# Multiplying ones where TensorE would wait, from a layer's second score pass to the first expert product

## The chip, the cores and the metric

The kernel runs on the 8 cores of one Trainium2 chip. Each core takes one of the 8 batch rows and reads every weight for itself; the cores exchange nothing. The metric is the device time in microseconds of the slowest core, from one launch. The median of three runs before the change is 482.2 us.

## The reference, cut to what matters

The model has two layers. Each has a cross attention of 100 queries over 722 keys (16 heads of 32) and a feed-forward part; the first feed-forward is a ternary one, the second a mixture of 8 experts. The change lies in the second attention, whose temperature comes from statistics of the scores, and in the routing ahead of the experts:

```python
scores = qk / math.sqrt(dk)                      # 16 heads, 100 x 722
mean_sim = scores.mean(axis=(-2, -1))
max_sim = scores.max(axis=-1).mean(axis=-1)
entropy_proxy = jnp.var(softmax(scores), axis=-1, ddof=1).mean(axis=-1)
t = jnp.exp(jnp.clip(mlp([mean_sim, max_sim, entropy_proxy]), LOG_T_MIN, LOG_T_MAX))
attn = softmax(qk / (2.0 * t)) ; out = attn @ V ; x = x + tanh(g) * (out @ Wo.T + bo)
# mixture: x is (8, 100, 512), 8 experts, k = 24 rows for each
affinity = softmax(x @ gate_w.T).T
gating, idx = top_k(affinity, k)
h = silu(x_in @ w_gate) * (x_in @ w_up) ;  x_e = h @ w_down
out = zeros.at[idx].add(gating * x_e)
```

## The kernel before, in words

There are two blocks, `trunk_stage` and `mixture_stage`, with a barrier of all engines between them. In each block every engine has its own list of instructions, written out by hand, and semaphores order the lists against each other. An engine works through its list in order.

Weights come in pieces of 1 MB. SyncE issues their transfers into 22 slots for the 96 expert pieces (`ORDER`, `MOE_SLOTS`). The trunk gives slots free one after another; the last ones are given free when all key and value units are done (`kv_mm`) and at the block's end. From the 23rd piece on a transfer is issued when an expert product has used a slot (`w_used`, in `product`).

The stretch that the change touches runs in this order:

1. **The second maxima phase** (`for h in range(NH)`, the score matmul of L627). For each head TensorE multiplies 32 rows of keys with the queries, two halves of 361 columns, into one of `SETS` = 4 pairs of banks; a half shows as two passes in the profile, so a head has four. VectorE takes the maximum (L985), ScalarE the exponentials with that maximum (L793), and the squares of these are summed by VectorE (L976, 11 heads) or ScalarE (L787, 5 heads). Head h waits until the exponentials of head h - 4 are done (`first_exp`), since it writes into the same banks. The four heads of a group lie on four different groups of 32 rows of the array.
2. **The temperature**: transposes of the maxima (L216, `transpose_tops`), the products of the last value unit (`unit(V1 + 5)`, L489) between three small MLP products (L636 to L645), then VectorE's scaling.
3. **Eight rounds of attention** (`scores`, L235 and L241; `exponentials`, L249; `weigh`, L266) with four projections (L283), and VectorE's residual.
4. **The mixture's head**: VectorE's norm, transposes (L1111), gate logits (L1116), softmax, transpose (L1119), top 24 on VectorE, transpose back (L1121), ranks (L1124), gather (L1128), and then the first expert product (L1144).

Of the kernel before, what the change touches and what calls it, by code (L numbers as in the profile page):

```python
# [6 lines left out]
F32R = mybir.dt.float32r  # L7
# [7 lines left out]
P = 128  # L15
NCORES = 8
NQ, D, NK = 100, 512, 722
NH, DH = 16, 32
# [6 lines left out]
BANK = 512  # L25
# [52 lines left out]
class Mem:  # L78
# [11 lines left out]
    def ps(self, name, shape, dt=F32):  # L90
        return self.ctx.enter_context(self.nc.psum_tensor(f"{self.tag}_{name}", shape, dt))

    def sem(self, name):
        self.sems.append(self.nc.alloc_semaphore(f"{self.tag}_{name}"))
        return self.sems[-1]
# [30 lines left out]

class State:
    pass


class Norm:
# [156 lines left out]
def trunk_stage(nc, S, A):  # L288

    with ExitStack() as ctx:  # L290
# [3 lines left out]
        big = m.ps("big", [P, 8, BANK])  # L294
# [19 lines left out]
        def arrived(kind, n):  # L314
# [13 lines left out]
        score1_mm, max1_ready, first_exp, square_act, square_dve, stat_ready, h1_mm, h1_act, h2_mm, h2_act, t_mm, clip_ready, inv_ready, mlp_ready, tops_out = (  # L328
            sem(n) for n in ("score1_mm", "max1_ready", "first_exp", "square_act", "square_dve", "stat_ready", "h1_mm", "h1_act", "h2_mm", "h2_act", "t_mm",
                             "clip_ready", "inv_ready", "mlp_ready", "tops_out"))  # L330
        SETS = NE_BUF = 4
# [8 lines left out]
        def head_banks(h):  # L340
            return big[:, 2 * (h % SETS):2 * (h % SETS) + 2, :]
# [6 lines left out]
        def unit_bank(u):  # L348
            return big[:, u if u < V0 else 6 + u % 2, :]

        def unit_left(u):

            if u < V0:
                return (k_act, FIRST_KEYS_ACT.index(u) + 1) if u in FIRST_KEYS_ACT else (k_dve, FIRST_KEYS_DVE.index(u) + 1)
            if UNITS[u][0] == "K":
                return k_act, len(FIRST_KEYS_ACT) + u - K1 + 1
            return v_act, u - V0 + 1 if u < K1 else KC + u - V1 + 1
# [16 lines left out]
        with nc.Block() as block:  # L374
# [95 lines left out]
            def _(pe):  # L470
                def unit(u, first=0, end=UNIT_MM):

                    kind, layer, g = UNITS[u]
                    if first == 0:
                        pe.wait_ge(*unit_left(u - 2))
                    bank = unit_bank(u)
                    w = W[0 if kind == "K" else 1]
                    before = W_BEFORE[2 * layer + (kind == "V")]
                    for k in range(first, end):
                        if g == 0 and k in (0, UNIT_MM // 2):  # L480
                            pe.wait_ge(w_rest, before + (2 if k else 1))
                        i, (sw, sc) = k // len(SPLIT), SPLIT[k % len(SPLIT)]
                        start, stop = k == 0, k == UNIT_MM - 1
                        if kind == "K":
                            o, cols = g // 2, UNIT_COLS[g % 2]
                            last = nc.tensor.matmul(bank[:, 0:cols.stop - cols.start], w[:, sw, i * D + o * P:i * D + (o + 1) * P], ctxT[:, sc, i, cols],  # L486
                                                    start=start, stop=stop)
                        else:
                            last = nc.tensor.matmul(bank[0:SIZES[g], :], ctxT[:, sc, i, g * P:g * P + SIZES[g]], w[:, sw, i * D:(i + 1) * D],  # L489
                                                    start=start, stop=stop)  # L490
                    if end == UNIT_MM:
                        if u in SUM_UNITS:
                            last = sum_partitions(SUM_UNITS[u], bank)
                        last.then_inc(kv_mm, 1)

                def sum_partitions(n, bank):

                    pe.wait_ge(part_sum, n + 1)
                    return nc.tensor.matmul(bank[:, SUM_AT:SUM_AT + 1], S.ones[:], S.abs_sum[:, n:n + 1], start=True, stop=True, skip_group_check=True)


                for i in range(DC):
                    for n, (sw, sc) in enumerate(((0, 0), (1, 0), (0, 1))):
# [7 lines left out]
                        for u in range(V0):  # L511
                            o, cols = u // 2, UNIT_COLS[u % 2]
                            last = nc.tensor.matmul(unit_bank(u)[:, 0:cols.stop - cols.start], W[0][:, sw, i * D + o * P:i * D + (o + 1) * P], ctxT[:, sc, i, cols],  # L513
                                                    start=(i == 0 and n == 0), stop=(i == DC - 1 and n == 2))
# [67 lines left out]
                for n in range(NPC):  # L582
                    if n >= 2:
                        pe.wait_ge(h_part, n - 1)
                    for k in range(2):
                        for c in range(DC):
                            last = nc.tensor.matmul(gu[0:NQ, 2 * (n % 2) + k, :], S.xqT[:, c, :], tern[:, k, c, n * BANK:(n + 1) * BANK],
                                                    start=(c == 0), stop=(c == DC - 1))
# [14 lines left out]
                for n in range(NPC):  # L603
# [3 lines left out]
                    for t in range(4):  # L607
                        last = nc.tensor.matmul(ffn_y[0:NQ, :], S.hqT[:, 4 * n + t, :], tern[:, 2, n, t * D:(t + 1) * D],
                                                start=(n == 0 and t == 0), stop=(n == NPC - 1 and t == 3))
# [10 lines left out]
                for h in range(NH):  # L620
                    c, r = h // HPC, DH * (h % HPC)
                    if h == 3:
                        pe.wait_ge(*unit_left(V1 + 4))
                    if h >= SETS:
                        pe.wait_ge(first_exp, h - SETS + 1)
                    for half in range(2):
                        last = nc.tensor.matmul(head_banks(h)[0:NQ, half, 0:KHALF], S.QM[r:r + DH, c, 0, :], KT1[r:r + DH, c, half * KHALF:(half + 1) * KHALF],  # L627
                                                start=True, stop=True)
                    last.then_inc(score1_mm, 1)

                pe.wait_ge(max1_ready, NH + 1)
                pe.wait_ge(first_exp, NH)
                T1.transpose_tops(tops1)
# [10 lines left out]
                pe.wait_ge(h2_act, 1)  # L644
                nc.tensor.matmul(mb[0:P, 0:NH], S.w3_all[:], S.hid2[:], start=True, stop=True).then_inc(t_mm, 1)  # L645
                unit(V1 + 5, 8)
                pe.wait_ge(tops_out, 1)
                pe.wait_ge(v_act, 2 * KC)
                for n in range(DC * ROUNDS + 1):
# [389 lines left out]
def mixture_stage(nc, S, A, out):  # L1039

    with ExitStack() as ctx:
# [23 lines left out]
        yb, ob, rb = (ps(n, [P, BANK]) for n in ("yb", "ob", "rb"))  # L1065
# [9 lines left out]
        with nc.Block() as block:  # L1075
# [30 lines left out]
            @block.tensor  # L1106
            def _(pe):

                pe.wait_ge(xs_ready, 1)
                for c in range(DC):  # L1110
                    last = nc.tensor.transpose(rb[:, c * NQ:(c + 1) * NQ], xs[0:NQ, c * P:(c + 1) * P], S.ident[0:NQ, 0:NQ])  # L1111
                last.then_inc(xT_mm, 1)
                pe.wait_ge(xT_ready, 1)
                pe.wait_ge(gw_in, 16)
                for c in range(DC):
                    last = nc.tensor.matmul(yb[0:NQ, 0:NE], xT[:, c, :], gwT[:, c, :], start=(c == 0), stop=(c == DC - 1))  # L1116
                last.then_inc(logit_mm, 1)
                pe.wait_ge(aff_ready, 1)
                nc.tensor.transpose(rb[0:NE, 0:NQ], aff[0:NQ, :], S.ident[0:NQ, 0:NQ]).then_inc(affT_mm, 1)  # L1119
                pe.wait_ge(mask_ready, 1)  # L1120
                nc.tensor.transpose(yb[0:NQ, 0:NE], maskT[:], S.ident[0:NE, 0:NE]).then_inc(mask_mm, 1)  # L1121
                pe.wait_ge(mask_out, 1)
                pe.wait_ge(pool_own, 3)
                nc.tensor.matmul(rb[0:NQ, 0:NE], upto[0:NQ, :], mask[0:NQ, :], start=True, stop=True).then_inc(rank_mm, 1)  # L1124

                pe.wait_ge(hot_ready, 1)
                for c in range(DC):
# [307 lines left out]
```

## Time and profile before

| what | value |
|---|---|
| median of three runs | 482.2 us (481.84 to 482.31) |
| the profiled execution | 482.32 us |
| its span on the slowest core, core 1 | 480.3 us (the 8 cores: 471.7 to 480.3 us) |
| TensorE busy | 399.9 us, 83% of the span |
| VectorE, ScalarE busy | 155.3 us, 153.6 us |
| DMA | 124.67 MB, mean 260 GB/s |
| mean granted clock of TensorE | 0.812 to 0.825 on the eight cores |

Times below are on core 1 and count from its first instruction, unless another core is named. The granted clock is a share of 2.4 GHz: 1.00 is the upper of the two levels, 0.50 is the lower one, 1.2 GHz. A busy TensorE includes the modelled tail of each matmul, so "busy 2.00 of 2.00" says that matmuls followed each other, not that the array was filled.

### The profile page before, as it was taken

The numbers are of one execution on the slowest core, as the hardware profiler recorded it, in microseconds if no ns is written. First come the engines' busy times: TensorE is split into PE (matmuls) and PEld (weight loads), VectorE is DVE, ScalarE is ACT, GpSimd is POOL, SyncE is SP. The second block draws the span as 40 slices with busy tenths as digits, with TensorE's granted clock in tenths as the row PEclk, the third lists the DMA queues.
The fourth block names the chain that finished last, engine by engine and source line by source line (L and its number), as shares of the span: only waits on it lengthen the run. The fifth ranks groups of instructions, "written<-read, shape, count | busy, mean of one in ns | idle before, by whom it ended". The sixth has DMA issues, their size and how long they took to land.

```text
span 480.3 us, 7521 instructions; the slowest of 8 cores (471.7 to 480.3 us)
## 1 busy us (share of the span) xinstructions
PE 399.9 (83%) x3189; PEld 238.5 (50%) x3189; DVE 155.3 (32%) x295; ACT 153.6 (32%) x248; POOL 7.6 (2%) x30
## 2 busy tenths in 40 slices
PE   3979998978797878894699999978979789779793
PEld 3975657756376445772355454434324325324440
DVE  2345587756552994123311111101001010010010
ACT  4383464855652684243121221110101101101110
POOL 1000000000001000002000000000000000000000
PEclk9999799999898655788589999966576576675787
DMA  8696254467499601942499999999999999999991
GB/s 207 232 348 230 89 186 167 151 168 251 159 316 338 249 1 41 316 175 93 172 299 320 353 337 343 349 345 338 319 346 342 339 350 348 343 329 334 342 352 70
DMA packets 19452, 124.67 MB, mean 260 GB/s; under 512 B 3084, under 2 KB 3220, under 8 KB 4700
## 3 DMA queue, kind: packets, MB, share of 16 engines
q1 hardware_dynamic: 19420, 124.20, 76.2%
q8 instruction: 25, 0.41, 0.3%
q14 instruction: 7, 0.06, 0.1%
HBM read 123.99 MB, written 0.20 MB: 259 GB/s over the span
## 4 chain that ended last, share of the span: by engine, by line
DMA 34%; PE 16%; DVE 1%; SPq 1%; ACT 1%; issue 1%
DMA ring<-in_moe_gate 27%; PE moe_gu L1144 7%; DMA ring<-in_moe_down 7%; PE moe_fb L1167 5%; PE moe_rb L1144 1%; SPq L1380 1%; PE moe_yb L1144 1%; PE moe_ob L1182 1%; PE moe_gu L1128 1%; PE moe_yb L1116 0%; PE moe_fb L1136 0%; DVE work L1269 0%; PE moe_rb L1111 0%; ACT KT L1221 0%; DVE best L1268 0%
## 5 line engine op out<-in xcount | busy, mean ns | idle before, releaser
L1144 PE MATMUL moe_gu<-ring,xe 128*32 128x512 f32 x512 | 87.5, 768 | 13.8 <-DMA ring<-in_moe_gate 11.2
L1167 PEld LDWEIGHTS moe_fb<-both,KT 128*128 128x128 f32 x512 | 72.7, 226 | 35.4 <-issue 34.1
L1291 DVE COPY KT<-moe_gu 128x512 f32<-128x512 f32 x32 | 22.1, 692 | 199.9 <-PE moe_gu L1144 199.9
L1167 PE MATMUL moe_fb<-both,KT 128*128 128x24 f32 x512 | 76.0, 300 | 0.5 <-ACT KT L1227 0.5
L1227 ACT COPY KT<-moe_gu 128x512 f32<-128x512 f32 x32 | 18.6, 586 | 114.7 <-PE moe_gu L1144 114.7
L489 PE MATMUL trunk_big<-w,ctxT 128*128 128x512 f32 (+1 forms) x144 | 43.0, 447 | 0.0
L1144 PEld LDWEIGHTS moe_gu<-ring,xe 128*32 128x32 f32 x512 | 13.4, 122 | 48.8 <-issue 47.8
L489 PEld LDWEIGHTS trunk_big<-w,ctxT 128*128 128x128 f32 (+1 forms) x144 | 27.6, 201 | 10.9 <-issue 5.0
L1144 PE MATMUL moe_rb<-ring,hT 128*32 128x512 f32 x128 | 21.8, 759 | 8.7 <-DMA ring<-in_moe_down 7.7
L1144 PE MATMUL moe_yb<-ring,hT 128*32 128x512 f32 x128 | 21.8, 758 | 8.0 <-DMA ring<-in_moe_down 8.0
L1233 ACT ACTIVATE sg<-moe_fb 128x96 f32<-128x96 f32 x32 | 8.0, 250 | 58.6 <-PE moe_fb L1167 58.6
L249 ACT ACTIVATE work<-trunk_big 128x1200 f32<-128x1200 f32 x16 | 18.7, 1170 | 24.0 <-PE trunk_big L241 24.0
L699 ACT ACTIVATE tern<-ring,neg_round 128x2048 fp8e4<-128x2048 f32 x12 | 23.9, 1998 | 6.7 <-DVE ring L849 6.7
L513 PE MATMUL trunk_big<-ctxT,w 128*128 128x362 f32 x96 | 18.2, 356 | 8.1 <-ACT ctxT L665 8.1
L627 PE MATMUL trunk_big<-KT,QM 32*100 32x361 f32 x64 | 19.8, 721 | 2.8 <-ACT work L793 2.0
L513 PEld LDWEIGHTS trunk_big<-ctxT,w 128*128 128x128 f32 x96 | 17.9, 211 | 8.1 <-issue 8.1
L486 PE MATMUL trunk_big<-ctxT,w 128*128 128x362 f32 (+1 forms) x96 | 19.2, 340 | 0.0
L881 DVE TENSOR_REDUCE tops<-trunk_big 100x1 f32<-100x722 f32 x16 | 14.1, 905 | 12.0 <-PE trunk_big L536 11.9
L793 ACT ACTIVATE work<-trunk_big,tops 100x722 f32<-100x722 f32 x16 | 13.6, 855 | 12.3 <-DVE tops L985 12.3
L266 PE MATMUL trunk_big<-work,V 128*32 128x100 f32 (+1 forms) x384 | 12.7, 268 | 4.8 <-ACT work L249 4.6
L486 PEld LDWEIGHTS trunk_big<-ctxT,w 128*128 128x128 f32 x96 | 15.5, 188 | 2.0 <-issue 1.1
L274 DVE RECIPROCAL rden<-trunk_big 128x100 f32<-128x100 f32 x8 | 6.3, 782 | 31.5 <-PE trunk_big L266 31.5
(192 smaller groups left out, 408.5 us busy)
## 6 DMA issues: line engine op xcount, KB each, us to landing
ring<-in_moe_gate SPq DMA_DIRECT2D x32, 1024.0 KB, 31.8
ring<-in_moe_up SPq DMA_DIRECT2D x32, 1024.0 KB, 32.4
ring<-in_moe_down SPq DMA_DIRECT2D x32, 1024.0 KB, 32.1
ring<-in_ffn SPq DMA_DIRECT2D x12, 1024.0 KB, 8.5
ring<-in_kv SPq DMA_DIRECT2D x3, 1024.0 KB, 16.9
ring<-in_wq SPq DMA_DIRECT2D x2, 1024.0 KB, 11.7
ring<-in_wo SPq DMA_DIRECT2D x2, 1024.0 KB, 12.5
ring<-in_ctx SPq DMA_DIRECT2D x4, 361.0 KB, 7.2
```

What stands on the lines that cost most here:

```text
L249: self.nc.scalar.activation(self.S.ET[:, n % 2].rearrange("p g t q -> p g (t q)"), self.banks[:, :, 0:CHUNKS * NQ], ACT.Exp).then_inc(self ...
L486: last = nc.tensor.matmul(bank[:, 0:cols.stop - cols.start], w[:, sw, i * D + o * P:i * D + (o + 1) * P], ctxT[:, sc, i, cols], start=star ...
L489: last = nc.tensor.matmul(bank[0:SIZES[g], :], ctxT[:, sc, i, g * P:g * P + SIZES[g]], w[:, sw, i * D:(i + 1) * D], start=start, stop=stop)
L513: last = nc.tensor.matmul(unit_bank(u)[:, 0:cols.stop - cols.start], W[0][:, sw, i * D + o * P:i * D + (o + 1) * P], ctxT[:, sc, i, cols], ...
L627: last = nc.tensor.matmul(head_banks(h)[0:NQ, half, 0:KHALF], S.QM[r:r + DH, c, 0, :], KT1[r:r + DH, c, half * KHALF:(half + 1) * KHALF], ...
L699: nc.scalar.activation(tern[:, n, k, :], piece("f", 4 * n + k), ACT.Sign, bias=S.neg_round[:], saturate=False).then_inc(tern_ready, 1)
L793: nc.scalar.activation(S.junk[0:NQ, n % NE_BUF, :].rearrange("p (s k) -> p s k", s=2), head_banks(n)[0:NQ, :, 0:KHALF], ACT.Exp, bias=S.to ...
L881: nc.vector.tensor_reduce(S.tops[0:NQ, h // HPC, h % HPC, 0:1].unsqueeze(2), bank[0:NQ, :, 0:KHALF], axis=AXY, op=ALU.max, negate=True).th ...
L1144: last = nc.tensor.matmul(bank[t * ST:(t + 1) * ST, :], operand(t), w[:, t * BANK:(t + 1) * BANK], start=start, stop=stop)
L1167: last = nc.tensor.matmul(fb[:, p % 2, at:at + CAP], parts[:, 2 * (p % 2) + k, t * P:(t + 1) * P], both[:], start=True, stop=True)
L1227: nc.scalar.copy(parts[:, 2 * (p % 2), :], gu[:, 2 * p % 3, :]).then_inc(gate_out, 1)
L1291: nc.vector.tensor_copy(parts[:, 2 * (p % 2) + 1, :], gu[:, (2 * p + 1) % 3, :]).then_inc(up_out, 1)
```

## The change

A helper `keep_busy` issues `count` matmuls: a 128 x 128 block of ones, typed as in the key and value units, times 512 columns of ones, into one bank. Nothing reads the result. It is called at eight places of TensorE's list. No other engine's list changes, and no semaphore is added; one wait of TensorE (`first_exp` for head 12) stands ahead of one call. The bank is one whose content is not needed at that point: that of the coming score, `big[:, 0]`, or `ob`.

```diff
+def keep_busy(nc, S, bank, count):
+    for _ in range(count):
+        nc.tensor.matmul(bank[:, 0:BANK], S.ones[:].bitcast(F32R), S.ones[:].bitcast(F32R).unsqueeze(1).broadcast_to([P, BANK // P, P]), start=True, stop=True)
...
                     if h >= SETS:
                         pe.wait_ge(first_exp, h - SETS + 1)
+                    if h >= SETS:
+                        keep_busy(nc, S, head_banks(h)[:, 0, :], 2)
                     for half in range(2):
...
+                pe.wait_ge(first_exp, NH - SETS + 1)
+                keep_busy(nc, S, big[:, 0, :], 10)
                 pe.wait_ge(max1_ready, NH + 1)
                 pe.wait_ge(first_exp, NH)
                 T1.transpose_tops(tops1)
...
                 unit(V1 + 5, 8)
+                keep_busy(nc, S, big[:, 0, :], 3)
                 pe.wait_ge(tops_out, 1)
...
+                keep_busy(nc, S, ob, 14)
                 pe.wait_ge(xs_ready, 1)
...
                 last.then_inc(xT_mm, 1)
+                keep_busy(nc, S, ob, 1)
...
                 last.then_inc(logit_mm, 1)
+                keep_busy(nc, S, ob, 4)
...
+                keep_busy(nc, S, ob, 8)
                 pe.wait_ge(mask_ready, 1)
...
+                keep_busy(nc, S, ob, 2)

                 pe.wait_ge(hot_ready, 1)
```

On TensorE, from the query projection of the second attention to the first MLP product, the list was (L627 is the score matmul, 32 for 16 heads; a count stands behind each row):

```order
L195 MATMUL trunk_big<-xnT,ring_63 128x100 x16
L627 MATMUL trunk_big<-KT_56,QM 100x361 x32
L216 MATMUL trunk_big<-ident,tops 128x100 x4
L489 MATMUL trunk_big<-w_69,ctxT 82x512 x4
L636 MATMUL trunk_big<-qk_heads,w_scaled 64x16
```

On the same engine and stretch it is now (L134 is the helper, L635 the score matmul; the pair of L134 and L635 rows comes twelve times, for heads 4 to 15):

```order
L201 MATMUL trunk_big<-xnT,ring_63 128x100 x16
L635 MATMUL trunk_big<-KT_56,QM 100x361 x8
L134 MATMUL trunk_big<-ones 128x512 x2
L635 MATMUL trunk_big<-KT_56,QM 100x361 x2
...
L134 MATMUL trunk_big<-ones 128x512 x10
L222 MATMUL trunk_big<-ident,tops 128x100 x4
L495 MATMUL trunk_big<-w_69,ctxT 82x512 x4
L646 MATMUL trunk_big<-qk_heads,w_scaled 64x16
```

The scores of heads 4 to 15, which followed each other directly, now each have two products of full height and width ahead of them, and ten more stand ahead of the transposes.

On TensorE in the mixture's head, from the transposes of the normalised rows to the first expert product, the list was:

```order
L1111 MATMUL moe_rb<-ident,V_57 128x100 x4
L1116 MATMUL moe_yb<-gwT,V_57 100x8 x4
L1119 MATMUL moe_rb<-ident,aff 8x100
L1121 MATMUL moe_yb<-ident,maskT 100x8
L1124 MATMUL moe_rb<-mask,upto 100x8
L1128 MATMUL moe_gu<-hot,V_57 128x192 x4
L1144 MATMUL moe_gu<-ring_64,xe 32x512 x4
```

It is now:

```order
L134 MATMUL moe_ob<-ones 128x512 x14
L1123 MATMUL moe_rb<-ident,V_57 128x100 x4
L134 MATMUL moe_ob<-ones 128x512
L1129 MATMUL moe_yb<-gwT,V_57 100x8 x4
L134 MATMUL moe_ob<-ones 128x512 x4
L1133 MATMUL moe_rb<-ident,aff 8x100
L134 MATMUL moe_ob<-ones 128x512 x8
L1136 MATMUL moe_yb<-ident,maskT 100x8
L1139 MATMUL moe_rb<-mask,upto 100x8
L134 MATMUL moe_ob<-ones 128x512 x2
L1144 MATMUL moe_gu<-hot,V_57 128x192 x4
L1160 MATMUL moe_gu<-ring_64,xe 32x512 x4
```

Fourteen products stand ahead of the mixture's first instruction on TensorE, and 15 more lie between its steps.

## Rows read from the trace of the kernel before

**Rows 1.** The page's part 4, the chain that ended last, by engine

```profile
DMA 34%; PE 16%; DVE 1%; SPq 1%; ACT 1%; issue 1%
```

**Rows 2.** Span and mean granted clock of two of the cores

```profile
core 1: 480.3 us, clock 0.812
...
core 6: 471.7 us, clock 0.820
```

**Rows 3.** Timeline of core 1 (start, length), TensorE, gather and first expert products

```profile
232.79 2.93 PE L1128 MATMUL moe_gu<-hot,V 100*128 100x192 f32 x8 [0.65 <-DVE hot L1277]
236.42 2.79 PE L1144 MATMUL moe_gu<-ring,xe 128*32 128x512 f32 x12 [0.70 <-issue]
```

**Rows 4.** The same on core 6, first expert products

```profile
227.74 2.79 PE L1144 MATMUL moe_gu<-ring,xe 128*32 128x512 f32 x12 [0.70 <-issue]
```

**Rows 5.** Stretches of 2 us: length, TensorE busy (count), granted clock, DMA

```profile
156.00:158.00 2.00, 0.19 (x4) 1.00 1.02 348
158.00:160.00 2.00, 1.79 (x7) 0.84 0.97 324
...
174.00:176.00 2.00, 2.00 (x8) 0.50 0.00 0
```

**Rows 6.** Longer stretches: length, busy of PE, PEld, DVE, ACT, POOL, clock, DMA

```profile
158.20:178.50 20.30, 18.31 (x48) 10.01 (x48) 20.16 (x41) 16.54 (x37) 0.00 (x0) 0.53 0.28 110
180.00:189.00 9.00, 8.36 (x26) 4.60 (x25) 3.98 (x15) 4.03 (x8) 0.00 (x0) 0.50 0.01 2
189.00:197.00 8.00, 6.55 (x120) 5.86 (x124) 1.27 (x3) 2.34 (x2) 0.00 (x0) 0.50 0.80 261
208.00:212.00 4.00, 3.90 (x141) 3.50 (x141) 0.03 (x1) 1.84 (x2) 0.00 (x0) 1.00 0.30 121
```

**Rows 7.** Timeline of the second maxima phase, matmuls (PE) and weight loads (PEld)

```profile
154.69 1.50 PE L627 MATMUL trunk_big<-KT,QM 32*100 32x361 f32 x16 [0.67 <-DVE QM L201]
...
158.21 18.39 PE L627 MATMUL trunk_big<-KT,QM 32*100 32x361 f32 x48 [2.02 <-ACT work L793]
...
166.34 0.28 PEld L627 LDWEIGHTS trunk_big<-KT,QM 32*100 32x100 f32 x1 [0.32 <-issue]
...
166.94 0.29 PEld L627 LDWEIGHTS trunk_big<-KT,QM 32*100 32x100 f32 x1 [0.32 <-issue]
...
179.84 0.90 PE L216 MATMUL trunk_big<-ident,tops 100*128 100x100 f32 x4 [3.25 <-ACT work L793]
```

**Rows 8.** Timeline of the first maxima phase, where scores and key units alternate

```profile
61.45 1.47 PE L536 MATMUL trunk_big<-KT,QM 32*100 32x361 f32 x8
62.84 1.39 PE L489 MATMUL trunk_big<-w,ctxT 128*82 128x512 f32 x5
...
65.15 1.47 PE L536 MATMUL trunk_big<-KT,QM 32*100 32x361 f32 x8
```

**Rows 9.** Timeline of the temperature, weight loads of L489, table load, first round

```profile
180.97 0.26 PEld L489 LDWEIGHTS trunk_big<-w,ctxT 128*82 128x82 f32 x1 [0.17 <-issue]
...
181.40 0.26 PEld L489 LDWEIGHTS trunk_big<-w,ctxT 128*82 128x82 f32 x1 [0.17 <-issue]
...
185.14 1.28 ACT L662 ACT_TABLE_LOAD   x1
...
186.94 0.22 ACT L805 ACTIVATE inv_t<-log_t 128x16 f32<-128x16 f32 x1 [0.31 <-DVE log_t L1021]
...
189.07 0.62 PE L235 MATMUL trunk_big<-top_parts,ones_r 32*128 32x300 f32 x4 [0.72 <-ACT V L690]
```

**Rows 10.** Timeline of the mixture's first steps and the first transfer behind a used slot

```profile
221.94 0.33 SPq L1079 DMA_DIRECT2D gwT<-in_gate_w  x1
...
224.21 0.93 PE L1111 MATMUL moe_rb<-ident,V 100*128 100x100 f32 x4 [4.58 <-DVE V L152]
...
225.71 1.51 PE L1116 MATMUL moe_yb<-gwT,V 128*100 128x8 f32 x8 [0.58 <-ACT V L1214]
...
238.40 0.33 SPq L1380 DMA_DIRECT2D ring<-in_moe_gate  x1
```

## The prediction

> **What bounds the kernel now.** I read the chain that ended last first. It is mostly DMA, with TensorE's share behind it [rows 1]: the second half of the run streams expert weights. So the question is what sets the start of that stream. The list of cores answers it. Core 6 ends at 471.7 us and core 1 at 480.3 us, 8.6 us apart [rows 2]. Their first expert products start at 227.74 and 236.42 us, 8.7 us apart [rows 3, 4]. The way from the first expert product to the end is 243.9 us on core 1 and 244.0 us on core 6. All slots are full before that product, and the next transfer is issued only when it has used one, at 238.40 us [rows 10]. So a microsecond won or lost on the way to the first expert product is one at the end, and everything the change does lies on this way.
>
> Next come the stretches of that way. In the second maxima phase VectorE is busy 20.16 of 20.30 us and TensorE 18.31 us, at a clock of 0.53 [rows 6]. VectorE sets the pace; TensorE has almost nothing to spare, which the idle time in front of its matmuls doesn't tell. The timeline shows why it just keeps up. Heads lie on different groups of 32 rows and run abreast: the first four heads, 16 passes, take 1.50 us [rows 7]. At half clock the passes of one head follow each other 0.60 us apart (166.34 to 166.94) [rows 7]; a head is 2.4 us long, and yet 12 heads, 48 passes, take 18.39 us, 1.53 us a head [rows 7].
>
> Then I looked at the clock by stretches. It is 1.00 from 156 to 158 us, where TensorE does 0.19 us of work, falls between 158 and 160 us, and is at 0.50 at 174 us with matmuls one behind the other, 2.00 of 2.00 us [rows 5]. It is still 0.50 from 180 to 189 us and from 189 to 197 us, and 1.00 from 208 us [rows 6].
>
> **The change, part by part.**
>
> *Twelve times two products in the maxima phase.* One product has 512 columns of the type of the key and value units; those follow each other 0.43 us apart at half clock (180.97 to 181.40) [rows 9], so 0.215 us at full clock. It uses all 128 rows of the array, so it can't run abreast of a score: it waits until the score ahead has streamed, and the next score waits for it. The first maxima phase has the same neighbours, at full clock: a pair of heads starts at 61.45 us, the units at 62.84, the next pair at 65.15 [rows 8]; scores run abreast within a pair and never with a unit. Two heads abreast are four passes of 0.30 us (half of 0.60), to 62.65, so a change from one to the other costs up to 0.19 us. I take 0.13, nearer to that row than to nothing. The Trainium skill (TensorE: Matmul & The Clock Gate, Part 3, The mechanism) says that matmuls on different row groups overlap, and that matmuls are otherwise strictly in order; the trace agrees in both [rows 7, 8], and by it a full-height product between two scores ends their overlap.
>
> A head then costs TensorE at half clock 2 x 0.43 + 4 x 0.60 + 2 x 0.13 = 3.52 us (bounds 3.26 and 3.64), against VectorE's pace of 1.53 us. TensorE becomes the bound. Is it half clock? Up to the fifth head, at 158.21 us, nothing has changed: the pause from 156 us is the same, and so the clock falls as before. Afterwards I expect 0.50 to stay. TensorE already had a score behind every score there, 2.00 of 2.00 us, and was not given more [rows 5]; from 180 to 189 us it had full-height units among small products, 8.36 of 9.00 us, and was not either [rows 6]. In the new mix, two thirds of the time still go to scores of 32 rows.
>
> So: 12 x 3.52 = 42.2 us from 158.21, less 0.6 us for the first 1.2 us at full clock (I put the fall at 159.4), ends at 199.8 us. VectorE and ScalarE then follow directly, without the backlog they have now.
>
> *Ten products ahead of the transposes.* They wait for nothing at that point and take 10 x 0.43 + 0.13 = 4.4 us, to 204.2 us. That is longer than the last maximum and exponentials need, so they hide those. The transposes start at 204.2 instead of 179.84 us [rows 7]: **+24.4 us** (bounds +21.3 and +25.8). Behind them are queued the last value unit and with it SyncE's wait for five expert pieces, but those slots fill long before the first expert product.
>
> *The temperature.* Ten dense full-array products should raise the clock. From 179.84 to 189.07 us is 9.2 us now. The part from the table load at 185.14 us on is ScalarE's and VectorE's and stays; the 5.3 us ahead of it are mostly TensorE's (8.36 of 9.00 us busy at 0.50) [rows 6, 9]. Half of that, 2.65 us, is the most; I take 2.3 us, since two GELUs lie between, and 0.4 us of the wait for the value copy at 189.07 us. The three products there lie in that wait. **-2.7 us** (bounds 0 and -3.1).
>
> *The rounds.* From 189 to 197 us 120 matmuls keep TensorE busy 6.55 us at 0.50; from 208 us 141 take 3.90 us at 1.00 [rows 6], half as long each. If the rounds start at full clock 3.3 us go at most; the exponentials between them keep some: **-3.0 us** (bounds 0 and -3.3).
>
> *The mixture's head.* The 14 products start with the block, at 221.94 us, and the transposes behind them start now at 224.21 us [rows 10]. At full clock they take 3.0 us and the transposes are 0.85 us late; at half clock 6.0 us and 3.85 us late. TensorE stands still ahead of the block, so I take 5 of 14 at half clock: 4.1 us, +1.9 us. The 15 others lie in waits for VectorE. In return the transposes (0.93 us), the logits (1.51 us) [rows 10], the gather (2.93 us) [rows 3] and the way to the first used slot (238.40 - 236.42 = 1.98 us) [rows 3, 10] run at up to twice the clock. Half of these 7.35 us would be 3.7; tails don't shrink, so I take 3.2. Net **-1.3 us** (bounds -2.8 and +3.9).
>
> The sum is 24.4 - 2.7 - 3.0 - 1.3 = +17.4 us. The profiled execution took 482.32 us, 0.1 us above the median of the runs, so about 499.5 us.
>
> **The rivals.**
>
> *The maxima phase runs at full clock after all, and the kernel gets faster.* The place is the fifth head: if TensorE were granted 1.00 through heads 4 to 15, a head would cost 0.43 + 1.2 + 0.2 = 1.83 us, 22.0 us in all, 3.6 us more than now. About 1 us of that comes back, since VectorE has no backlog left, and the ten products take 2.15 us, inside the wait. With the gains behind it: 3.6 - 1.0 - 2.7 - 3.0 - 1.3 = -4.4 us, 478 us. It decides at the point where the clock no longer falls between 158 and 160 us. The Trainium skill (TensorE: Matmul & The Clock Gate, Why this matters for your kernels) says that a TensorE kept busy without a break gets past its half clock; by that rule this rival would be the forecast. The trace disagrees for these scores: TensorE is busy 2.00 of 2.00 us at 0.50 [rows 5]. Chance 0.09.
>
> *The added products cost nothing in the maxima phase.* They slip beside the scores, VectorE stays the bound, and only the gains and some 1 us of the ten products remain: -6 us, 476 us. Against it speaks the order in the first phase [rows 8]. Chance 0.03.
>
> *Part of the phase at full clock.* Half of the heads at 1.83 us: 10 us less than my sum, 489 us. Chance 0.03.
>
> *The gains don't come.* The clock is lost again behind each pause, and the 14 products run at half clock: 24.4 + 3.9 = +28 us, 510 us. Chance 0.05.
>
> **How the numbers follow.** My forecast holds 0.80: 499 us, from 492 to 505 us by its own bounds. The range of 490 to 505 us leaves out the two faster rivals, the half case and the one without gains, 0.20 together. A measurement of this kernel can tell about 0.2%, 1 us, from no change. The faster cases hold 0.12, the slower ones 0.88; I move 0.02 to no change, for mixtures of them.
>
> **What would show it.** The score matmuls should span 44 to 46 us where they span about 22 us now, at a clock of 0.50, with scores waiting for the added products and VectorE idle about half the time. The first transposes should start near 204 us. From there to the first round should take 6 to 7 us instead of 9.2 us, and the first expert product should start near 253 us, with the same 243 to 244 us behind it. I am wrong if the clock in the maxima phase reads near 1.00, or if scores are seen to start while an added product streams.

## The result and the profile after

The changed kernel takes 506.99 us (median of 4 runs, 505.47 to 507.47) against 482.04 us for the kernel before on the same chip (4 runs, 481.84 to 482.31). The ratio is 1.049, with an interval of 1.0453 to 1.0528: it is 25 us slower. The forecast was 499 us, from 490 to 505 us: the direction was right, and the size fell short by 8 us. The profiled execution took 505.47 us. Runs in which a die showed a lower clock are left out of all comparisons.

The end still follows the expert weights, as in [rows 1]. The first line is the chain that ended last, by engine (page, part 4):

```profile
DMA 33%; PE 15%; DVE 1%; ACT 1%; issue 0%; SPq 0%
```

The list of cores (span, mean granted clock) answers to [rows 2]. Core 1 is the slowest again, at a higher mean clock than before, and yet 23.2 us later:

```profile
core 1: 503.5 us, clock 0.833
core 2: 496.0 us, clock 0.828
```

So the way from the first score of the second maxima phase to the first expert product is read in terms. The last column is the mean of the eight cores, which takes out when a core happens to reach the stretch.

| term | forecast | core 1, before and after | core 1 | mean of 8 cores |
|---|---|---|---|---|
| first score of the phase starts | 0 | 154.7, 149.5 us | -5.2 | +0.5 |
| from it to the transposes of the maxima | +24.4 | 25.15, 52.36 us | +27.2 | +26.7 |
| transposes to the first round | -2.7 | 9.23, 6.53 us | -2.7 | -2.8 |
| rounds, to the end of the last projection | -3.0 | 30.6, 34.1 us | +3.6 | +1.0 |
| mixture's head, to the first expert product | -1.3 | 16.8, 15.2 us | -1.6 | -1.4 |
| first expert product to the end | 0 | 243.9, 245.8 us | +1.9 | -0.2 |
| sum | +17.4 | span 480.3, 503.5 us | +23.2 | +23.8 |

Two rows miss: the maxima phase by 2 to 3 us, and the rounds by 4.0 us in the mean and 6.6 us on core 1, with the other sign.

**The maxima phase.** The timeline of TensorE (start, length, line) shows one head behind the other. Where a row begins inside the modelled tail of the row ahead, the starts are what counts:

```profile
152.98 0.73 PE L134 MATMUL trunk_big<-ones 128*128 128x512 f32 x2 [2.02 <-ACT work L804]
...
163.14 1.22 PE L134 MATMUL trunk_big<-ones 128*128 128x512 f32 x2
164.29 2.72 PE L635 MATMUL trunk_big<-KT,QM 32*100 32x361 f32 x4
166.94 1.22 PE L134 MATMUL trunk_big<-ones 128*128 128x512 f32 x2
168.09 2.72 PE L635 MATMUL trunk_big<-KT,QM 32*100 32x361 f32 x4
...
197.40 4.63 PE L134 MATMUL trunk_big<-ones 128*128 128x512 f32 x10
201.83 0.72 PE L222 MATMUL trunk_big<-ident,tops 100*128 100x100 f32 x4
```

A head now costs 166.94 - 163.14 = 3.80 us where it cost 1.53 us in [rows 7]. The order is strict: two products, four passes, two products, and the heads that ran abreast don't any longer. The same stretch as in the first row of [rows 6] (length, busy of PE, PEld, DVE, ACT, POOL with their counts, granted clock, DMA share, GB/s):

```profile
158.20:178.50 20.30, 20.30 (x33) 7.58 (x32) 8.22 (x17) 7.43 (x16) 0.00 (x0) 0.50 0.18 75
```

VectorE has fallen from 20.16 to 8.22 us of 20.30, and TensorE is busy all the time at 0.50. The maxima now wait for scores; of those who waited for L635 the trace names (us, times):

```profile
  DVE tops L996: 25.7, 12
```

The rule of the Trainium skill (TensorE: Matmul & The Clock Gate, Why this matters for your kernels) that a TensorE kept busy gets past its half clock does not hold here: 20.30 of 20.30 us busy, and 0.50 granted.

**The rounds.** The temperature and the start of the rounds, both at 0.50 in [rows 6], run at 0.98 and 1.00 now, as forecast, and still the rounds take longer. Two stretches of the rounds, the one just before them, and the whole:

```profile
202.00:208.00 6.00, 5.60 (x30) 3.37 (x28) 2.01 (x8) 2.71 (x6) 0.00 (x0) 0.98 0.00 0
208.30:219.20 10.90, 6.40 (x205) 5.60 (x205) 2.92 (x6) 3.51 (x3) 0.00 (x0) 1.00 0.92 275
219.20:222.70 3.50, 3.50 (x71) 3.00 (x74) 0.00 (x0) 1.17 (x1) 0.00 (x0) 0.52 1.00 307
226.20:233.00 6.80, 6.20 (x81) 3.95 (x81) 1.32 (x3) 1.17 (x1) 0.00 (x0) 0.50 0.45 177
208.40:242.50 34.10, 26.56 (x616) 19.39 (x616) 6.78 (x15) 10.86 (x10) 0.00 (x0) 0.85 0.59 187
```

The clock is 1.00 at the start, but reads 0.52 from 219.2 us and 0.50 from 226.2 us. On this core each fall lies behind a stand of TensorE, an idle time that no semaphore explains; in brackets is the idle time ahead of a matmul and what ended it. (A stand doesn't always bring a fall: core 2 has stands of 0.87 and 2.89 us, a clock of 1.00 throughout, and rounds of 29.1 us.)

```profile
208.36 0.41 PE L241 MATMUL trunk_big<-top_parts,ones_r 32*128 32x300 f32 x4 [0.76 <-DVE top_parts L229]
...
219.14 0.51 PE L247 MATMUL trunk_big<-QMs,KT 32*82 32x100 f32 x7 [2.64 <-issue]
...
226.81 0.55 PE L272 MATMUL trunk_big<-work,ones 82*32 82x100 f32 x3 [2.40 <-issue]
```

The DMA queues of the core name a candidate. In each of the two stands (216.4 to 219.2 and 223.8 to 227 us) one packet of 16 KB of the queue that the profile calls "instruction" is read, while the weight queue, q1, takes the engines (packets, MB, share of 16 engines):

```profile
q1 hardware_dynamic: 93, 0.75, 94.2%
q8 instruction: 1, 0.02, 2.0%
...
q1 hardware_dynamic: 135, 0.97, 96.5%
q8 instruction: 1, 0.02, 2.6%
```

From 227 to 242.5 us come three more such packets, with q1 at 14.2%, and no stand. In the kernel before, core 1 has one such stand in its rounds:

```profile
202.46 0.68 PE L266 MATMUL trunk_big<-work,ones 128*32 128x100 f32 x18 [1.69 <-issue]
```

One packet is read between 200 and 202.6 us, with q1 at 101.6%. Three later ones see no stand, though the first of them, at 206.4 us, falls into a stretch with DMA still at 0.97; so a full DMA alone doesn't make a stand. It was there to be read: "issue" on a TensorE that is otherwise dense.

The place of the stands says more. Counted from the first matmul of the rounds, every stand of over 0.3 us in the kernel before lies ahead of the 239th or the 365th matmul, on whichever core; in the changed kernel ahead of the 202nd or the 330th. The first place moves by 37, and 37 products (24, 10 and 3) were added in the trunk ahead of the rounds. In the experiments below it moves by 13 where 13 are added, by 24 where 24 are, and by 25 where 25 are. So a stand belongs to a place in TensorE's list of instructions and not to a time or a wait. The Trainium skill (Runtime: NRT & Kernel Launch, Instruction fetch mechanics) says that instructions come in blocks of 16 KiB through a DMA queue of the sequencer's own and that crossing a block is mostly hidden. The block size agrees with these rows; that it is hidden does not, if the stands are such crossings, where weights fill the engines.

**The mixture's head.**

```profile
244.83 3.45 PE L134 MATMUL moe_ob<-ones 128*128 128x512 f32 x14 [2.34 <-PEq L88]
248.12 0.51 PE L1123 MATMUL moe_rb<-ident,V 100*128 100x100 f32 x4
...
255.38 1.57 PE L1144 MATMUL moe_gu<-hot,V 100*128 100x192 f32 x8
...
257.65 1.92 PE L1160 MATMUL moe_gu<-ring,xe 128*32 128x512 f32 x16 [0.70 <-issue]
```

The 14 products delay the transposes by 1.0 us on seven cores, core 1 among them (5.6 instead of 4.6 us behind the rounds), and by 2.6 us on core 2, and the steps behind them are faster: the gather takes 1.57 us where it took 2.93 us in [rows 3]. The first expert product starts at 257.65 us, against 236.42 us in [rows 3].

### The profile page after: what moved, and what is told of

The parts are those of the page before. It is cut to its first block, busy times and chain, and to the rows that moved or that the text cites. A ratio compares the mean times of both kernels' runs of the same rounds, so it can differ in the third digit from the quotient of the medians.

```text
span 503.5 us, 7653 instructions; the slowest of 8 cores (496.0 to 503.5 us)
## 1 busy us (share of the span) xinstructions
PE 425.3 (84%) x3255; PEld 247.3 (49%) x3255; DVE 156.6 (31%) x295; ACT 154.4 (31%) x248; POOL 7.6 (2%) x30
## 4 chain that ended last, share of the span: by engine, by line
DMA 33%; PE 15%; DVE 1%; ACT 1%; issue 0%; SPq 0%
DMA ring<-in_moe_gate 27%; DMA ring<-in_moe_down 7%; PE moe_gu L1160 6%; PE moe_fb L1183 5%; PE moe_rb L1160 1%; PE moe_yb L1160 1%; PE moe_ob L134 1%; PE moe_ob L1198 1%; SPq L1396 0%; PE moe_gu L1144 0%; DVE work L1285 0%; PE moe_yb L1129 0%; PE moe_fb L1152 0%; ACT KT L1237 0%; DVE best L1284 0%
## 5 line engine op out<-in xcount | busy, mean ns | idle before, releaser
L1160 PE MATMUL moe_gu<-ring,xe 128*32 128x512 f32 x512 | 84.2, 741 | 17.7 <-DMA ring<-in_moe_gate 16.7
L495 PE MATMUL trunk_big<-w,ctxT 128*128 128x512 f32 (+1 forms) x144 | 38.1, 408 | 0.1
L635 PE MATMUL trunk_big<-KT,QM 32*100 32x361 f32 x64 | 33.4, 731 | 0.7 <-DVE QM L207 0.7
L495 PEld LDWEIGHTS trunk_big<-w,ctxT 128*128 128x128 f32 (+1 forms) x144 | 25.1, 182 | 9.8 <-issue 3.8
L519 PEld LDWEIGHTS trunk_big<-ctxT,w 128*128 128x128 f32 x96 | 18.4, 216 | 9.0 <-issue 9.0
L134 PE MATMUL trunk_big<-ones 128*128 128x512 f32 x37 | 19.7, 654 | 2.0 <-ACT work L804 2.0
L635 PEld LDWEIGHTS trunk_big<-KT,QM 32*100 32x100 f32 x64 | 12.0, 237 | 15.8 <-issue 14.5
## 6 DMA issues: line engine op xcount, KB each, us to landing
ring<-in_moe_down SPq DMA_DIRECT2D x32, 1024.0 KB, 32.5
```

What stands on the lines that cost most here:

```text
L134: nc.tensor.matmul(bank[:, 0:BANK], S.ones[:].bitcast(F32R), S.ones[:].bitcast(F32R).unsqueeze(1).broadcast_to([P, BANK // P, P]), start=T ...
L1160: last = nc.tensor.matmul(bank[t * ST:(t + 1) * ST, :], operand(t), w[:, t * BANK:(t + 1) * BANK], start=start, stop=stop)
```

## The experiments

They ran on chips on which the kernel before takes about 485 us, so ratios are compared, each to the kernel before in the same rounds. Of the changed kernel on such a chip there is no timed run; its 1.049 is from the first chip.

### The products of the heads taken away, or alone, or of 32 rows

In the first kernel the two products per head go, and the rest of the change stays:

```diff
-                    if h >= SETS:
-                        keep_busy(nc, S, head_banks(h)[:, 0, :], 2)
```

> The changed kernel without the two products ahead of each of heads 4 to 15; all other added products stay. Theory (full-height products between the scores end their overlap and make TensorE the bound of the second maxima phase): the score matmuls span 21 us again from first to last start, as before the change, instead of 46 to 48 us, and the total falls to about 479 us (handover +0.9, temperature -1.5 to -2.7, rounds 0 to +1, mixture's head -1.6 against 482.0). Rival (the other added products and the stalls in the rounds carry most of the loss): the total stays above 490 us.

Measured: 0.9914 (0.9886 to 0.9943), faster than before. The scores span 21.1 us again. The second kernel has these products alone: all other calls of `keep_busy` are gone.

> The kernel before plus only the two products ahead of each of heads 4 to 15. Theory (full-height products between scores): the scores span 46 to 48 us, the way from there to the transposes shrinks to about 3 us, since VectorE has no backlog, the temperature stays at 9.2 us (half clock), and the total is 505 to 509 us. Rival (the other parts carry the loss): the total stays below 495 us.

Measured: 1.0516 (1.0474 to 1.0559). The scores span 46.8 to 47.7 us. The 24 products are the whole loss, and a little more than that: 1.049 / 0.9914 = 1.058 by the one way, 1.052 by the other.

In the third kernel the same 24 products use only the 32 rows of the head that follows, so that they can run abreast as the scores do:

```diff
-def keep_busy(nc, S, bank, count):
+def keep_busy(nc, S, bank, count, rows=slice(0, P)):
...
-        nc.tensor.matmul(bank[:, 0:BANK], S.ones[:].bitcast(F32R), S.ones[:].bitcast(F32R).unsqueeze(1).broadcast_to([P, BANK // P, P]), start=True, stop=True)
+        nc.tensor.matmul(bank[:, 0:BANK], S.ones[rows, :].bitcast(F32R), S.ones[rows, :].bitcast(F32R).unsqueeze(1).broadcast_to([n, BANK // P, P]), start=True, stop=True)
...
-                        keep_busy(nc, S, head_banks(h)[:, 0, :], 2)
+                        keep_busy(nc, S, head_banks(h)[:, 0, :], 2, slice(r, r + DH))
```

> The changed kernel with the two products ahead of a head on the 32 rows of that head alone; same count, same 512 columns, same time per product. Theory (the full height is what costs, since the products then cannot run abreast of other heads' scores): a head gets 2.4 + 0.9 us long but four heads still run abreast, the scores span 21 to 24 us, the clock there stays at 0.50, and the total is 478 to 483 us. Rival (the extra time on TensorE's list costs, whatever the height): the scores span over 40 us and the total stays near 505 us.

Measured: 0.9978 (0.9951 to 1.0004). The scores span 22.6 us on all cores. As many matmuls with as many columns cost 1.5 us where the full-height ones cost 26. The same window in the three kernels, in their order:

```profile
160.00:176.00 16.00, 15.93 (x44) 9.24 (x42) 15.86 (x33) 12.67 (x29) 0.00 (x0) 0.50 0.29 117
```

```profile
160.00:176.00 16.00, 16.00 (x26) 6.23 (x26) 7.59 (x16) 5.68 (x12) 0.00 (x0) 0.50 0.14 60
```

```profile
160.00:176.00 16.00, 16.00 (x60) 11.62 (x56) 15.37 (x30) 12.56 (x27) 0.00 (x0) 0.50 0.15 61
```

VectorE (the third busy time in each row: 15.86, 7.59 and 15.37 us) is busy nearly throughout, and so the bound, in the first and the third. TensorE reads 0.50 and fully busy in all three; that number alone does not tell which of them is held up by it. So what costs is the height: a product over all rows ends the overlap of the scores.

### One product per head

```diff
-                        keep_busy(nc, S, head_banks(h)[:, 0, :], 2)
+                        keep_busy(nc, S, head_banks(h)[:, 0, :], 1)
```

> The changed kernel with one product ahead of each of heads 4 to 15 instead of two. Theory (TensorE is the bound of the second maxima phase at half clock, so each product costs its own time and a change of rows costs whatever the count): a head takes 3.8 - 0.6 = 3.2 us, the scores span 40 to 41 us, and the total is 498 to 502 us. Rival (the loss is in the change between full height and 32 rows alone, or the clock rises with less work): the span stays at 46 to 48 us or falls below 35 us.

Measured: one run of 501.5 us. The scores span 42.0 to 43.0 us, more than expected. A head costs 161.92 - 158.54 = 3.38 us:

```profile
158.54 0.80 PE L134 MATMUL trunk_big<-ones 128*128 128x512 f32 x1
159.27 2.72 PE L635 MATMUL trunk_big<-KT,QM 32*100 32x361 f32 x4
161.92 0.80 PE L134 MATMUL trunk_big<-ones 128*128 128x512 f32 x1
```

The second product of a pair therefore adds 3.80 - 3.38 = 0.42 us, the 0.43 us of [rows 9]. Four passes at 0.60 us are 2.4 us, so the first product with both changes costs 3.38 - 2.4 = 0.98 us, of which 0.55 us are the two changes: 0.27 us each, where the prediction took 0.13 and bounded it at 0.19. Both values came from the first maxima phase, at full clock [rows 8], and went into a sum at half clock as they were; twice 0.13 us is 0.26 us. The total lies in what was expected, 498 to 502 us, but this is a single run.

### The weight pieces behind the rounds

Six pieces of 1 MB are issued as the rounds begin and fill the DMA engines during them. Here SyncE issues them when the rounds are done; all of the change stays:

```diff
+                sp.wait_ge(T1.pv_mm, DC * ROUNDS)
                 expert_pieces(13, 18, own_slots=False)
```

> The changed kernel, but the six expert pieces that SyncE issues during the attention rounds are issued when the rounds' last product is done. Theory (the two stalls of TensorE in the rounds that wait for nothing in the profile, 2.6 and 2.4 us on the slowest core, are fetches of its instructions that queue behind the weight transfers): the stalls shrink below 1 us each, the clock no longer falls behind them, and the rounds take 26 to 29 us instead of 30 to 34 us. Rival (the stalls come from where the added instructions put the fetches, whatever the transfers do): stalls of 2 us and more remain and the rounds stay at 30 to 34 us. The total can go either way, 498 to 508 us, since nine pieces then arrive late.

Measured: 1.0686 (1.0629 to 1.0743), slower still, outside what was expected of the total. The rounds did what the theory of the instruction fetch said, and a little better: 24.6 us on six cores, 25.9 us on two (these show an early fall of the clock without a stand), where the changed kernel has 29.1 to 34.1 us. The whole of them on core 1:

```profile
213.60:238.30 24.70, 21.74 (x616) 16.19 (x616) 6.85 (x15) 10.86 (x10) 0.00 (x0) 1.00 0.03 7
```

The same 616 matmuls at a clock of 1.00 throughout, and the waits of TensorE in them (us, times, longest) hold no "issue" any longer:

```profile
PE trunk_big L241 <- ACT work L255: 2.2, 5, 1.4
PE trunk_big L241 <- DVE top_parts L229: 0.8, 1, 0.8
PE trunk_big L289 <- DVE xn L282: 0.5, 1, 0.5
```

Five instruction packets are read in this window too, with the weight queue at 1.9%. What differs is when. TensorE's work from the first matmul of the rounds to the first packet, in the changed kernel and here:

```profile
208.36:216.85 8.49, 6.34 (x201) 5.51 (x202) 2.84 (x6) 3.51 (x3) 0.00 (x0) 1.00 0.89 272
```

```profile
213.60:217.64 4.04, 2.63 (x86) 2.41 (x90) 1.58 (x3) 1.68 (x2) 0.00 (x0) 1.00 0.00 0
```

Here the packet is read after 72 to 87 matmuls on all cores, long ahead of the place. In the changed kernel it is read after 136 on cores 4 and 6, which have no stand at the first place; after 170, 180 and 188 on three cores, which stand 0.87, 1.33 and 1.71 us; and after all 201 on the other three, which stand 2.08 to 2.82 us. The later the packet, the longer the stand. What was lost lies in the mixture's head, from 7.3 us between transposes and gather to 18.4 to 22.0 us, for a reason that had been overlooked: the gate weights are issued behind the six pieces, on the same queue.

```profile
259.94 1.47 PE L1130 MATMUL moe_yb<-gwT,V 128*100 128x8 f32 x8 [13.04 <-DMA gwT<-in_gate_w]
```

The next two kernels load the gate weights earlier, in the trunk, and move the pieces as above. One has no products at the heads, the other has none at all:

```diff
+                sp.dma_start(S.gwT[:].rearrange("p c e -> p (c e)"), A["gate_w"]).then_inc(S.gw_in, 16)
...
+                sp.wait_ge(T1.pv_mm, DC * ROUNDS)
                 expert_pieces(13, 18, own_slots=False)
...
-                sp.dma_start(gwT[:].rearrange("p c e -> p (c e)"), A["gate_w"]).then_inc(gw_in, 16)
```

> No products between the scores, the other added products kept; the six expert pieces are issued when the rounds are done, and the gate weights, which stood behind them in the queue, are loaded in the trunk. Theory (TensorE's instruction fetches queue behind the pieces in the rounds, and the transfers then run without a pause from the rounds' end to the last piece): the rounds take 24.6 to 26 us on all cores, no stall of 1.5 us or more is left in them, the way from the mixture's transposes to the gather is 7.3 us again, and the total is 474 to 478 us (ratio 0.98 to 0.99). Rival (what the rounds win is lost as pieces come later): the ratio is 0.99 to 1.00, as without the products between the scores alone.

> The kernel before, without any added product, with the same two moves of transfers (six pieces behind the rounds, gate weights in the trunk). Theory (the stalls of the rounds are there without the change too and go with the transfers): no stall of 1.5 us or more in the rounds, the rounds 26 to 28 us instead of 30.5 to 32.6 us (they still begin at half clock), total 477 to 481 us (ratio 0.99 to 1.00). Rival (the stalls come with the added instructions): the rounds stay at 30 to 33 us.

Measured: 0.996 (0.9932 to 0.9988) and 1.0058 (1.0037 to 1.0079). Rounds of 24.6 to 26.0 us in the first, 27.0 to 27.7 us in the second, against 30.5 to 32.6 us in the kernel before; no stands in either. So the stands are no product of the change: the kernel before has them, and they go with the transfers there too. But in both the way from the first expert product to the end grows, to 249.6 to 253.5 and 249.7 to 252.6 us: more than the rounds had won. From the end of the rounds on, DMA is full:

```profile
211.00:252.00 41.00, 36.03 (x209) 21.62 (x209) 10.31 (x35) 8.84 (x18) 2.69 (x9) 0.79 1.00 327
```

In the changed kernel only the mixture's three pieces are left there: the DMA share is 0.66 from 242.5 to 257.6 us, and 0.04 in the 2 us behind. The "same 243 to 244 us" thus holds only while the slots are full ahead of the first expert product; where the pieces come late, the transfers set the end. The rival on the total was right in the first, and the total expected of the second was missed.

Half of the pieces late is the middle way (three at once, three behind the rounds), on the kernel without the products at the heads and with the gate weights loaded in the trunk:

```diff
-                expert_pieces(13, 18, own_slots=False)
+                expert_pieces(13, 16, own_slots=False)
+                sp.wait_ge(T1.pv_mm, DC * ROUNDS)
+                expert_pieces(16, 18, own_slots=False)
```

> As the kernel with no products between the scores and late pieces, but only three of the six pieces (and the three of the mixture's start) are issued behind the rounds; the other three go out at once, as before. Theory (a piece costs 3.1 us of transfer; nine late pieces are 28 us and do not fit into the some 19 us between the rounds' end and the first used slot, six pieces of 18.5 us do, and three early ones are through before TensorE's first fetch in the rounds): rounds 24.6 to 27 us, the way from the first expert product to the end 244 to 247 us instead of 250 to 253 us, total ratio 0.97 to 0.985. Rival (any piece in the rounds delays a fetch): stalls of 2 us remain, rounds 29 us or more, ratio 0.99.

Measured: 475.95 us, 0.9815 (0.978 to 0.985), faster than the kernel before. The rounds take 25.2 to 27.3 us on seven cores, and 243.3 to 248.1 us follow the first expert product (244 to 247 us had been expected). Core 2 kept a long stand and has 29.9 us of rounds; six of the others have one of 0.5 to 1.4 us:

```profile
PE trunk_big L272 <- issue: 2.7, 1, 2.7
```

### The other products, apart

Only the ten and the three in the trunk, without those of the heads and of the mixture:

> Only the 13 products behind the last score and behind the last value unit. Theory (the 29 products of the mixture's head pay their own price: later transposes against faster steps): the way from the rounds' end to the first expert product is 16.8 us, as it was before and as it is with the 29 products, and the ratio is the one without the products between the scores, 0.988 to 0.995. Rival (the mixture's products carry the gain): the ratio is 0.995 to 1.00.

Measured: 0.9959 (0.9927 to 0.9992). Behind the rounds it takes 4.6 + 8.6 + 3.6 = 16.8 us to the first expert product, as before; with the mixture's 29 products, in the first experiment, 7.2 + 7.3 + 2.3 = 16.8 us on most cores. What the faster steps win, the delay of the transposes takes there; in the changed kernel, where the delay is 1.0 us on most cores, 1.6 us are left. The ratio lies above what was expected (0.988 to 0.995) and with the rival, that the mixture's products carry the gain (0.995 to 1.00), but its interval holds both, and it overlaps with that of the first experiment's kernel. So a gain of the 29 is neither shown nor excluded.

Five instead of 14 products ahead of the mixture's transposes, once on the fast kernel above and once on the first experiment's:

```diff
-                keep_busy(nc, S, ob, 14)
+                keep_busy(nc, S, ob, 5)
```

> The same, with 5 products instead of 14 ahead of the mixture's transposes. Theory (14 products make the transposes 1 to 2.6 us late, 5 fit into the wait for the norm): the way from the rounds' end to the transposes is 4.6 to 5.5 us instead of 5.6 to 7.7 us; the steps behind keep their 7.3 and 2.3 us if the clock stays up; total 0 to 2 us below the kernel with 14. Rival (fewer products let the clock stay at half): the steps to the gather go back to 8 us and more, no gain.

> The changed kernel without the products between the scores, 5 instead of 14 ahead of the mixture's transposes, transfers as in the changed kernel. Theory: transposes 4.6 us behind the rounds' end instead of 5.7 to 7.2 us, total 1 to 2.5 us below the kernel with 14, ratio to before 0.985 to 0.99. Rival (the clock stays at half behind five products): the steps to the gather take 8 us and more, ratio 0.99 to 0.995.

Measured: 0.9839 (0.9806 to 0.9871) and 0.9895 (0.9857 to 0.9932), neither apart from its parent's interval. The delay of the transposes is gone (4.6 us), but from there to the gather it takes 9.0 to 10.0 us on seven cores of the first and 9.0 to 9.2 us on six of the second (7.7 us on the rest), where 7.3 us had been: in the first the clock reads 0.50 from 211 to 221 us on core 1, and 0.50 to 0.83 on the eight cores. The rivals were right that the steps to the gather get slower. They do not take all of it: in the mean of the cores the way to the first expert product is 16.0 and 15.6 us, against 16.7 us in both parents, and the second ratio lies where its theory had it (0.985 to 0.99). A gain of 1 us is too small to be shown by these totals.

## Why the prediction was right in direction and short in size

**The maxima phase: mechanism right, size short.** That a full-height product runs abreast of no score, that TensorE becomes the bound at a clock of 0.50, and that VectorE then idles over half the time is what the trace shows, and the 32-row kernel shows that the height is the cause. The clock was 0.50 as forecast. The mis-sized term is the change between product and score: 0.13 us, bounded at 0.19, measured at 0.27 us. Over twelve heads that is 12 x 2 x 0.14 = 3.4 us. An error of the sum took a part of it back by luck: for 1.2 us at full clock the prediction took 0.6 us off, but they do the work of 2.4 us at half clock and save 1.2 us. Core 1 shows that: from the first added product to the ten it takes 197.40 - 152.98 = 44.4 us, 1.2 us less than 12 x 3.80 us. Of 3.4 - 0.6 = 2.8 us, the trace has 2.7 us from the first to the last start of a score: 47.2 us where 199.8 - 0.6 - 154.7 = 44.5 us follow from the prediction. The ten products took what was forecast, and the term is +27.2 us on core 1 and +26.7 us in the mean for +24.4 us.

**The temperature: right.** 6.53 us from the transposes to the first round, forecast 6 to 7 us, at a clock of 0.98.

**The rounds: the step that failed.** The prediction took them as a stretch whose length is that of TensorE's matmuls, so that full clock from the start would take 3.0 us off, at worst nothing. It read busy time and clock of two windows, 189 to 197 and 208 to 212 us, and not the idle time between them, where the stand of 1.69 us lies. Measured is +1.0 us in the mean and +3.6 us on core 1. The clock's part was sized well: without the transfers the rounds take 27.5 us in the kernel before and 25.0 us with the whole change (means of the cores, on other chips), 2.5 us less. The term that the prediction put at nothing without a reason is the stands, with the falls of the clock behind them. Against those two values the rounds with transfers are 31.5 - 27.5 = 4.0 us longer before the change and 32.5 - 25.0 = 7.5 us longer after it. Moving the transfers removes every stand, with the whole change and without any of it, which shows that the transfers cause them.

That it is the fetch of TensorE's instructions which is delayed was not varied by itself, but what the traces show fits it at each point: the first place moves by one matmul for each product added ahead, a 16 KB instruction packet is read in each stand or just ahead of it, it is read late beside the transfers and early without them, and the later it is read, the longer is the stand. Why it comes earlier on one core than on another, and why the stands cost more after the change than before it, stays open.

**The mixture's head: right in sum.** -1.6 us on core 1 and -1.4 us in the mean for -1.3. Both parts of it were smaller on core 1 than forecast: 1.0 us of delay for 1.9 and 2.7 us of gain for 3.2; on core 2 the delay was 2.6 us. As an edit it gives nothing that could be measured in the total.

**The end follows the first expert product: held for this change** (243.7 us before and 243.5 us after, mean of the cores), and not in the kernels with late transfers, where the condition in the prediction, all slots full, no longer held.

In the means the misses add up: 17.4 + 2.3 (maxima phase) + 4.0 (rounds) + 0.5 (the start of the phase) - 0.1 (temperature) - 0.1 (head) = 24.0 us, and the first expert product starts on average 24.0 us later. The rival "the gains don't come" gave 510 us and came near the result, but by another way: the gains of the temperature and of the head came; only those of the rounds were taken by the stands.

## What to carry to other kernels

Products that keep TensorE's clock up belong where it really stands still; between narrow matmuls that run abreast on different rows they must use the same rows as these or be left out, and how busy TensorE reads does not tell whether it has room. Where a dense stretch of small matmuls shows idle time that no semaphore ends, count the matmuls ahead of it: if the count is the same on every core and moves with instructions added ahead, look at the instruction packets and at what the transfers do beside them. Thinning the weight transfers during that stretch won about as much as the products did (0.9815 against 0.9914 with 14 products ahead of the mixture, on different chips; 0.9839 against 0.9895 with five, on one chip, with intervals that touch), as long as the slots are still full when the weights are needed. A gain at the start of a stretch is only worth its sum if nothing inside the stretch takes it away, so read the idle time in it and not only its clock.

## What the runs showed of the hardware that was not expected

- Beside weight transfers that took 94% and more of the DMA engines, TensorE stood for 0.9 to 3.4 us in the rounds, always ahead of the 202nd or the 330th matmul, where a 16 KB packet of instructions had come late: after 170 to 201 matmuls where there was a stand at the first place, after 136 where there was none, and after 72 to 87 without these transfers. Without them the rounds took 24.6 us on most cores instead of 29.1 to 34.1 us.
- The first full-height product behind 32-row passes, with the change back, costs 0.98 us at half clock, where one behind another costs 0.42 us.
- 24 products of 32 rows cost 1.5 us, 24 of 128 rows 26 us.
- A load of 16 KB behind six pieces of 1 MB on the same queue held TensorE for 13.04 us.
